# Laying VectorE's small jobs in other tiles of a causal expert attention

**Profiler page.** The page is one execution under the profiler, slowest core; times in us unless marked ns, Lnnn a source line. Parts: engine busy times, 40 slices in busy tenths (PEclk is TensorE's granted clock), DMA queues, the critical chain, the costliest instruction groups (busy, mean ns, idle before and its releaser), DMA issues.

```text
span 3499.7 us, 61478 instructions
## 1 busy us (share of the span) xinstructions
PE 3071.6 (88%) x24258; PEld 1635.1 (47%) x24258; DVE 2505.4 (72%) x3640; ACT 1913.4 (55%) x2502; POOL 1269.3 (36%) x1904
## 2 busy tenths in 40 slices
PE   8946788879999959999999999999999999999993
PEld 5445344435555434445444444444544444444442
DVE  0075456546666457888888888889888888888881
ACT  0034455534444315666667667667667666666662
POOL 0033111111211122354454454454454455455455
PEclk9966799989999958999999999999999999999996
DMA  6500000000000012222222222222222212222210
GB/s 236 200 1 1 1 1 1 1 1 1 1 1 1 1 39 41 38 46 46 39 47 42 43 45 38 48 42 40 47 41 44 46 36 50 42 39 50 39 28 7
DMA packets 64265, 131.96 MB, mean 38 GB/s; under 512 B 38233, under 2 KB 38361, under 8 KB 61913
## 3 DMA queue, kind: packets, MB, share of 16 engines
q1 hardware_dynamic: 63979, 128.02, 16.8%
HBM read 38.78 MB, written 4.19 MB: 12 GB/s over the span
## 4 chain that ended last, share of the span: by engine, by line
PE 40%; DVE 14%; ACT 6%; issue 3%; POOL 1%; SPq 0%; DMA 0%; POOLq 0%; DVEq 0%
PE exp_ps_o L1769 12%; PE exp_ring L1754 10%; DVE exp_all_max L2073 8%; PE exp_ring L1731 6%; ACT exp_probs L1947 4%; PE exp_ps_m L1800 3%; PE exp_ring L1746 3%; PE exp_ps_m L1784 1%; PE exp_ps_m L1822 1%; DVE exp_mix L2155 1%; PE exp_ps_m L1856 1%; PE exp_ps_m L1817 1%; DVE exp_lg L2141 1%; PE exp_ps_m L1832 1%; PE exp_ps_m L1792 1%
## 5 line engine op out<-in xcount | busy, mean ns | idle before, releaser
L2073 DVE TENSOR_REDUCE exp_all_max<-exp_ring 128x2 f32<-128x1024 f32 (+3 forms) x1280 | 1411.0, 1111 | 216.3 <-PE exp_ring L1746 150.0
L1947 ACT ACTIVATE exp_probs<-exp_ring 128x1024 f32<-128x1024 f32 (+1 forms) x1280 | 1187.8, 937 | 558.9 <-PE exp_ring L1754 556.6
L1754 PE MATMUL exp_ring<-exp_q,exp_k 64*128 64x512 f32 (+3 forms) x3072 | 645.8, 427 | 79.9 <-DVE exp_all_max L2073 74.9
L2310 POOL TENSOR_SCALAR_AFFINE_SELECT exp_probs<-exp_probs 128x256 f32<-128x256 f32 x1024 | 411.2, 415 | 750.0 <-ACT exp_probs L1947 743.1
L1769 PE MATMUL exp_ps_o<-exp_probs,exp_v 128*32 128x512 f32 (+3 forms) x6144 | 640.9, 506 | 0.9 <-POOL exp_probs L2310 0.6
L1731 PE MATMUL exp_ring<-exp_k,exp_q 63*128 63x512 f32 (+3 forms) x3072 | 547.3, 372 | 61.6 <-ACT exp_probs L1947 43.1
L1754 PEld LDWEIGHTS exp_ring<-exp_q,exp_k 64*128 64x128 f32 x3072 | 280.9, 185 | 581.1 <-DVE exp_all_max L2073 281.2
L1731 PEld LDWEIGHTS exp_ring<-exp_k,exp_q 63*128 63x128 f32 x3072 | 290.9, 190 | 127.7 <-ACT exp_probs L1947 67.4
L1746 PE MATMUL exp_ring<-exp_masks 64*128 64x128 bf16 (+1 forms) x3072 | 261.6, 244 | 0.0
L1279 DVE TENSOR_REDUCE att_neg_max<-att_ps_s 128x1 f32<-128x1024 f32 x128 | 156.4, 1224 | 113.7 <-PE att_ps_s L1127 113.7
L1243 ACT ACTIVATE att_probs<-att_ps_s 128x1024 f32<-128x1024 f32 x128 | 131.1, 1024 | 183.7 <-PE att_ps_s L1127 183.7
(11 more groups left out here) (314 smaller groups left out, 4387.6 us busy)
## 6 DMA issues: line engine op xcount, KB each, us to landing
tok_x<-x SPq DMA_DIRECT2D x16, 2176.0 KB, 9.1
exp_q<-exp_q_hi SPq DMA_DIRECT2D x512, 64.0 KB, 2.4
exp_k<-exp_k_hi SPq DMA_DIRECT2D x128, 128.0 KB, 2.4
exp_q<-exp_q_lo SPq DMA_DIRECT2D x256, 64.0 KB, 2.3
exp_k<-exp_k_lo SPq DMA_DIRECT2D x128, 64.0 KB, 2.4
exp_live<-exp_sees SPq DMA_DIRECT2D x256, 32.0 KB, 2.0
exp_q<-exp_m_rows SPq DMA_DIRECT2D x256, 4.0 KB
out<-exp_o SPq DMA_DIRECT2D x16, 256.0 KB, 2.6
```

What stands on the lines that cost most here:

```text
L1754: last = nc.tensor.matmul(slot[:, e, at:at + w], k_in[n][64 * e:64 * e + 64, P * kb:P * kb + P], q_in[n][j][64 * e:64 * e + 64, q0:q0 + w] ...
L1947: nc.scalar.activation(probs[:, (NSTEP * g + step) % 3, 2 * j:2 * j + 2, 0:w], ring[2 * (NTILE * g + p) % 3][:, :, 0:w], ACT.Exp, scale=fl ...
L2073: nc.vector.tensor_reduce(out, scores, axis=AX_X, op=ALU.max, negate=True).then_inc(s["s1_max"], 1)
L2310: last = nc.gpsimd.affine_select(block, block, pattern=[[0, 2], [1, P]], base=0, channel_multiplier=-1, compare_op=ALU.is_ge, fill=zero)
```

**Timings so far.**

| what | value |
|---|---|
| time, median of 3 runs | 3511.28 us (3489.93 to 3529.35) |
| time of the profiled execution | 3501.54 us |
| its span | 3499.7 us |
| mean granted TensorE clock | 0.939 of full speed |
| TensorE busy | 3071.6 us (88%) |
| VectorE busy | 2505.4 us (72%) |
| ScalarE busy | 1913.4 us (55%) |
| GpSimd busy | 1269.3 us (36%) |
| row maxima (L2073) on VectorE | 1280 instructions, 1411.0 us, idle before them 216.3 us |
| exponentials (L1947) on ScalarE | 1280 instructions, 1187.8 us |

**Reference program.**

```python
h = h + _L1_ffn_ref(_layernorm(h, axis=-1), ...)

sx = jnp.einsum('bsh,ndh->bnsd', x, hl_w) + hl_b[None, :, None, :]
pad = sx == 0
q = jnp.einsum('bnsd,neod->bneso', sx, wq)
k = jnp.einsum('bnsd,nod->bnso', sx, wk)
v = jnp.einsum('bnsd,nod->bnso', sx, wv)
scores = jnp.einsum('bnesd,bntd->bnest', q, k) * d ** 0.5 + causal
att = jax.nn.softmax(scores, axis=-1)
qkv = jnp.einsum('bnest,bntd->bnesd', att, v)
qkv = jnp.where(pad[:, :, None], 0.0, qkv)
out = jnp.transpose(qkv, (0, 1, 3, 2, 4)).reshape(b, nh, s, ne * d)
gs = jax.nn.softmax(jnp.einsum('bnsf,nef->bnse', out, gate_w) + gate_b[None, :, None, :], axis=-1)
mixed = jnp.einsum('bnsed,bnse->bnsd', out.reshape(b, nh, s, ne, d), gs)
hn = layernorm(mixed + resid, ln_g, ln_b)
f_n = jnp.transpose(hn, (0, 2, 1, 3)).reshape(b, s, h)
fx = f_n.reshape(b, s, nh, d)
pm = fx == 0
hx = jnp.where(pm, 0.0, fx @ fc1_w.T + fc1_b)
hx = jax.nn.relu(hx)
hx = jnp.where(pm, 0.0, hx @ fc2_w.T + fc2_b)
hx = layernorm(hx + fx, fnorm_g, fnorm_b)
fout = hx.reshape(b, s, h)
fg = jax.nn.softmax(fout @ fgate_w.T, axis=-1)
return (fout.reshape(b, s, nh, d) * fg[..., None]).reshape(b, s, h)
```

**Change tried.** The small jobs get other places. The normalisation of an image, which ran in the first head of the image before it, runs one head earlier, in the fourth head of the image before that; for image 1 it runs before the first body. The gate of the head before starts one tile sooner. The query projections 2 and 3 go from the third to the fourth head. The zeroing after the first feed-forward product is done in two halves, and the steps of the output normalisation come one tile later.

```diff
+    def total(self, dve, q, u, xn_used, b=None):
+        dve.wait_ge(xn_used.sem, xn_used.before(q, self.U))
+        self.nc.vector.reduce_sum(...).then_inc(self.sum.sem, 1)
+    def deviation(self, dve, q, u, b=None):
...
-EXTRA_ITEMS = {(0, 0): ("v", 0), (0, 3): ("v", 1), (0, 13): ("x", 0), (0, 17): ("x", 1), (0, 19): ("q", 0),
+EXTRA_ITEMS = {(0, 3): ("v", 0), (0, 7): ("x", 0), (0, 9): ("v", 1), (0, 13): ("x", 1), (0, 17): ("q", 0),
                (1, 3): ("q", 1), (1, 9): ("k", 0), (1, 13): ("k", 1), (1, 17): ("fxT", 0), (1, 19): ("f1", 0),
-               (2, 3): ("f1", 1), (2, 7): ("f2", 0), (2, 9): ("s", 0), (2, 13): ("s", 1), (2, 17): ("q", 2),
-               (2, 19): ("q", 3), (3, 9): ("foT", 0), (3, 13): ("m", 0), (3, 15): ("fg", 0), (3, 17): ("fg", 1)}
-GATE_AT = (10, 11, 12, 13, 15, 16)
-MIXED_AT, OUT_AT = ((1, 0), (1, 1), (1, 4), (1, 5)), ((2, 9), (2, 10), (2, 13), (2, 14))
+               (2, 3): ("f1", 1), (2, 7): ("f2", 0), (2, 9): ("s", 0), (2, 13): ("s", 1), (3, 3): ("q", 2),
+               (3, 7): ("q", 3), (3, 9): ("foT", 0), (3, 13): ("m", 0), (3, 15): ("fg", 0), (3, 17): ("fg", 1)}
+GATE_AT = (9, 10, 11, 12, 14, 15)
+MIXED_AT, OUT_AT = ((1, 0), (1, 1), (1, 4), (1, 5)), ((2, 10), (2, 11), (2, 14), (2, 15))
+LIVE_AT = ((2, 3), (2, 5))
+NORM_AT = ((3, 10), (3, 11), (3, 14))
...
# ScalarE, in a head
-                        if p == 14 and not (first and n == 0):
+                        if p == 13 and not (first and n == 0):
                             gate_exp(g - 1)
-                        if n == 0 and p == 4 and not last:
-                            ln.square(act, b + 1, 0)
+                        if (n, p) == NORM_AT[1] and b + 2 < B:
+                            ln.square(act, b + 2, 0)
...
# VectorE, before the bodies
+            ln.center(dve, 1, 0, ln.out, b=1)
             for p in range(NTILE):
                 maximum(0, p)
+                if p == 3:
+                    ln.variance(dve, 1, 0)
...
# VectorE, in a head
-                            if p == 7:
+                            if p == 6:
                                 gate_inverse(g - 1, (n - 1) % NH)
...
-                            elif p == 19:
+                            elif p == 18:
                                 gate_mix(g - 1, (n - 1) % NH, b)
-                        if n == 0 and not last:
-                            if p == 2:
-                                ln.center(dve, b + 1, 0, ln.out, b=b + 1)
-                            elif p == 5:
-                                ln.variance(dve, b + 1, 0)
+                        if (n, p) in NORM_AT and b + 2 < B:
+                            if (n, p) == NORM_AT[0]:
+                                ln.total(dve, b + 2, 0, ln.out, b=b + 2)
+                            elif (n, p) == NORM_AT[1]:
+                                ln.deviation(dve, b + 2, 0, b=b + 2)
+                            else:
+                                ln.variance(dve, b + 2, 0)
...
-                            elif (n, p) == (2, 5):
-                                live_hidden(b - 1)
+                            elif (n, p) in LIVE_AT:
+                                live_hidden(b - 1, LIVE_AT.index((n, p)))
...
# GpSimd, in a head
-                        if n == 0 and not last:
-                            if p == 6:
-                                ln.inverse_root(pool, b + 1, 0)
-                            elif p == 8:
-                                wait(pool, "x_mm", 2 * b + 2)
-                                ln.scale_twice(pool, b + 1, 0, xn2)
+                        if n == 3 and b + 2 < B:
+                            if p == 15:
+                                ln.inverse_root(pool, b + 2, 0)
+                            elif p == 17:
+                                wait(pool, "x_mm", 2 * b + 4)
+                                ln.scale_twice(pool, b + 2, 0, xn2)
...
-                            if p == 8:
+                            if p == 7:
                                 gate_products(g - 1, (n - 1) % NH)
-                            elif p == 15:
+                            elif p == 14:
                                 gate_coefficients(g - 1)
-                            elif p == 17:
+                            elif p == 16:
                                 gate_weights(g - 1, (n - 1) % NH)
```

More of the change, by code:

```diff
@@ L308, in center @@
     def center(self, dve, q, u, xn_used, b=None):
+        self.total(dve, q, u, xn_used, b)
+        self.deviation(dve, q, u, b)
+    def total(self, dve, q, u, xn_used, b=None):
+        dve.wait_ge(xn_used.sem, xn_used.before(q, self.U))
+        self.nc.vector.reduce_sum(self.stat[u][:, 0, :], self.st.tw.h_at(q if b is None else b), axis=AX_X
+                                  ).then_inc(self.sum.sem, 1)
+    def deviation(self, dve, q, u, b=None):
         nc, stat, h = self.nc, self.stat[u], self.st.tw.h_at(q if b is None else b)
-        dve.wait_ge(xn_used.sem, xn_used.before(q, self.U))
-        nc.vector.reduce_sum(stat[:, 0, :], h, axis=AX_X).then_inc(self.sum.sem, 1)
         dve.wait_ge(self.sum.sem, self.sum.now(q))
@@ L1819, in tail @@
                 elif kind == "f2":
-                    wait(pe, "f1_live", b + 1)
+                    wait(pe, "f1_live", 2 * b + 2)
                     for t in range(NT):
@@ L2022, in _ @@
                     high(kind, 0, j, early_banks[i % len(early_banks)])
+            ln.square(act, 1, 0)
             maxima(0, 0)
@@ L2172, in norm_step, with live_hidden @@
                                             ALU.add).then_inc(s["n_eps"], 1)
-            def live_hidden(b):
-                wait(dve, "f1_sb", 2 * b + 2)
-                nc.vector.scalar_tensor_tensor(hx[0:64, :], fT[:, :], 0.0, hx[0:64, :], ALU.not_equal,
+            def live_hidden(b, j):
+                wait(dve, "f1_sb", 2 * b + j + 1)
+                cols = slice(512 * j, 512 * j + 512)
+                nc.vector.scalar_tensor_tensor(hx[0:64, cols], fT[:, cols], 0.0, hx[0:64, cols], ALU.not_equal,
                                                ALU.mult).then_inc(s["f1_live"], 1)
@@ L2288, in _ @@
                 norm_step(mixed, 2 * b, k)
-            live_hidden(b)
+            for j in range(2):
+                live_hidden(b, j)
             live_out(b)
@@ L2435, in _ @@
                     nc.gpsimd.memset(q_in[n][j][:, :].bitcast(F32), 0.0).then_inc(s["q_zero"], 1)
+            ln.inverse_root(pool, 1, 0)
+            wait(pool, "x_mm", 2)
+            ln.scale_twice(pool, 1, 0, xn2)
             mixed_at = {(1, 2): 0, (1, 3): 1, (1, 6): 2, (1, 7): 3, (1, 9): 4, (1, 10): 5, (1, 12): 6, (1, 13): 7,
```

**After the run.** The edit saved 0.61% of the run time.

The changed kernel takes 3490.75 us (median of 20 runs, 3476.76 to 3511.11) against 3511.48 us before (20 runs, 3489.93 to 3529.35). The ratio is 0.9939 with a 95% interval of 0.9922 to 0.9957: 0.6% or about 21 us faster. The profiled execution has a span of 3480.2 us at a mean granted clock of 0.941 (before 3499.7 us and 0.939).

The account below looks back on a forecast made before the run. VectorE's queue, not TensorE's, was taken to set the first head's pace for long stretches. Gains of 2.5 and 1 us less 1 us lost give 2.5 us net, about 37 us over some 15 images: 3474 us, between 3435 and 3515.

Parts of the forecast that it names:

- the three outcomes named: Whole kernel against before: faster by over 1% with chance 0.49, within 1% 0.43, slower by over 1% 0.08.
- 2.5 us back in the first head: First head, last stage: about 2.6 us of VectorE's normalisation work leaves for the fourth head, returning 2.5 us an image.
- 1 us in the third head beyond the projections, whose neighbours stay nearly as dense: Third head: 1 us an image back beyond the two leaving projections; jobs around the second feed-forward product stay nearly as dense.
- 1 us lost in the fourth head: Fourth head: it receives the moved VectorE work, about 30 us in all, still under its time, and loses 1 us.
- The counterexample: Fourth head: new jobs, with GpSimd's root and scaling, cost 2 us an image more than the first head returns; about 3540 us.
- The gate chain gives nothing: Gate chain, moved one tile sooner: it keeps its distances and gives nothing.
- The pool: Last stage, per image: TensorE's 5.6 us of waits for maxima plus 1.8 us of lost clock, about 7.4 us to recover.

**Why the prediction was right in its direction and wrong in its parts.**

**The main cause.** The gain comes from the third head, which gives 53 us back over the 13 inner images; the fourth takes 42 us of it away again. Before, GpSimd's square of the output normalisation held up a short VectorE cast of the maxima (0.97 instead of 0.17 us) in front of two further small jobs. TensorE stood still for 1.42 us and then ran near its lower clock level for about 4 us (granted clock 0.56 there, 0.95 over the head). Moving the normalisation's four steps one tile later, alone in the kernel before, took the third head from 36.8 to 33.7 us and the kernel to 3475.0 us, ratio 0.9873. In the changed kernel with the normalisation alone at its old tiles, the cast started ahead of the square and lasted 0.30 us, and the gap was 0.70 us. With the gate chain at its old tiles as well, the cast of 0.97 us and a gap of 1.41 us returned. So about half of the gap was the cast, the rest the small jobs ahead of the same maximum. Where the gap came back and the clock stayed at 1.00, it cost 1.5 us; the other half of the 3.1 us is lost clock.

In the fourth head the next image's normalisation, put behind two projections, makes ScalarE wait 1.15 us for VectorE before a square that stands ahead of the exponentials; TensorE waits 1.51 us and in every second image loses clock too. With that square one tile later the kernel took 3473.8 us, with the square as it was but the projections left in the third head 3467.9 us, against 3490.75 us for the change as made.

**The total** was forecast at 3474 us, within 3435 to 3515, and measured at 3490.75: in the range and faster, but by 0.6% and not 1.1%. The likeliest of the three outcomes named, faster by over 1%, did not come; within 1% had 0.43. That the number fell inside is partly luck: the steps below missed in both directions and in part cancelled.

**"2.5 us back in the first head"** was wrong: it gave 0.5 us (33.5 to 33.0; 0.3 us cut at an instruction that did not move). The step that failed is the reading of the head's length and of what limits it. The window taken, 36.49 us, began 0.5 us late and ran 3.5 us into the next head; from mark to mark the head is

```profile
2514.47:2547.95 33.48, 32.48 (x304) 17.07 (x304) 31.02 (x45) 22.91 (x30) 15.51 (x28) 1.00 0.26 49
```

and TensorE is busy for 32.48 us of that, 97%. VectorE's queue did not set its pace; even in the window taken TensorE was the busier (34.81 us against 34.06). Four head lengths whose sum, 136.6 us, disagrees with the 133.1 us from image to image should have shown the slip.

**"1 us in the third head beyond the projections, whose neighbours stay nearly as dense"** was too small. Cut at the unmoved instruction the head lost 4.4 us. The two projections are 1.2 us of that (with them left in place it takes 33.6 us instead of 32.4), so 3.2 us came from the places of small jobs, and the output normalisation moved alone gave 3.1 us. The sum counted how much work VectorE has between two points and not whether a short job meets a long GpSimd one, nor that a gap can cost clock as well. The output normalisation's one-tile shift was not priced at all, and it was the step that mattered most.

**"1 us lost in the fourth head"** was too small too: cut the same way it took 2.0 us more in one image and 3.6 us in the next. The two projections are 1.3 us of that, since with the square one tile later the head takes 32.6 us against 31.3 before; the misplaced square cost the other 0.7 or 2.3 us. The counterexample, that the fourth head's new jobs make TensorE wait, named the right head but the wrong engine: not GpSimd's root and scaling but ScalarE's square, in order ahead of the exponentials.

**"The gate chain gives nothing"** did not hold. With the chain alone at its old tiles in the changed kernel, the time was 3505.3 us and the last stage 2043.1 instead of 2035.8 us. The fourth head alone took 9.5 us more over the 13 inner images, by lost clock in 11 of them instead of 7, and why is open. The chain keeps its own distances but not those to other jobs: with the normalisation at its old tiles, its place decides whether the cast meets the square. In the second head it brought no gain over before (31.8 us both): a wait of 1.2 us for a maximum went, and one of 1.23 us came, since GpSimd now does the gate's weights ahead of the last normalisation step.

**The pool** of 7.4 us an image, waits for maxima and lost clock, was of the right kind: the three best variants run at 129.8 to 129.9 us an image, 3.2 to 3.3 us under the 133.1 before.

**What to carry to other kernels.**

When jobs are moved between places on a full engine, follow the semaphores that they carry: a job moved on one engine sets the time of jobs on the others, and an in-order queue passes the wait on to whatever stands behind it. Place a consumer that shares a queue with the critical work at least one slot after its producer (ScalarE's square stood in the same tile as the subtraction that feeds it), and keep short VectorE jobs out of the time of long GpSimd ones. Change one table entry at a time: here one of them alone was worth more than twice the whole set in the last stage (44.1 against 16.7 us), and the average busy shares (TensorE 88% before and after) showed none of it.

**What the runs showed of the hardware that was not expected.**

- A short gap of TensorE can cost more than its length, and not every time. After the same 1.51 us gap in the fourth head of the changed kernel 8 matmuls took 1.93 us in one image and 1.07 us in the next, and the head 34.7 and 33.1 us; in other variants also 36.3 us: steps of about 1.6 us. In the three best variants (the square one tile later, the projections left in the third head, the output normalisation moved alone) all 52 inner heads have a clock of 1.00. The Trainium skill's page "TensorE: Matmul & The Clock Gate", section "A second HAM failure mode: psum-queue depth-cycling", describes a kernel in which TensorE idles briefly between groups of matmuls and its clock swings between the two levels. The traces agree in part. The third head of the kernel before lost clock in every inner image (0.95 over the head) behind a 1.42 us gap. The changed kernel with gate chain and normalisation both at their old tiles kept 1.00 behind 1.41 us, and so did the second head of the kernel before behind a wait of 1.2 us. What decides in which image the clock falls stays open.
- In these traces the start order decides what a meeting of VectorE and GpSimd costs. The 128x16 cast took 0.97 us when GpSimd's 1.04 us square had started 0.1 us before it, and 0.30 us when the cast was 0.24 us ahead. A small VectorE addition with two inputs, one tile earlier, was stretched by GpSimd's subtraction in the same way, to 0.40 us (median of all 64: 0.18) and ended 0.04 us behind it.
- The layers ahead of the last stage differ between executions though their code is the same. The first mixing sum starts at 1387.3 us in the profile of the kernel before and at 1406.7 us in that of the variant with the output normalisation moved alone. From 350 to 760 us the granted clock is 0.94 in the first and 0.89 in the second. The runs of one kernel spread as widely, 3476.76 to 3511.11 us for the changed one. Single totals are therefore uncertain by about 20 us, as much as the change is worth, and the stage was compared by itself.
